# Query heads through a rank of 64 instead of a folded matrix, and the weight rounding moved to the output projections

**Profiler page.** The page is one execution under the profiler, slowest core; times in us unless marked ns, Lnnn a source line. Parts: engine busy times, 40 slices in busy tenths (PEclk is TensorE's granted clock), DMA queues, the critical chain, the costliest instruction groups (busy, mean ns, idle before and its releaser), DMA issues. The chain is left out here.

```text
span 1496.1 us, 17549 instructions
## 1 busy us (share of the span) xinstructions
PE 1272.3 (85%) x6296; PEld 959.9 (64%) x6312; DVE 1000.2 (67%) x1580; ACT 685.3 (46%) x1202; POOL 451.9 (30%) x348
## 2 busy tenths in 40 slices
PE   5999999879999995999866047599879999989799
PEld 4666666468886884788742035368768888568555
DVE  5898898859997336237858999627767545553456
ACT  2765565458886211702227333262245523441263
POOL 0454454467872003003009472300015520000000
PEclk9999999979999997996878568797989997999899
DMA  6333342132550002000050000100021102000201
GB/s 215 108 130 117 119 165 88 43 90 67 131 131 22 1 0 92 0 2 35 2 198 6 0 0 1 57 29 1 2 71 50 49 1 113 1 1 0 111 2 57
DMA packets 57536, 86.34 MB, mean 58 GB/s; under 512 B 21904, under 2 KB 40688, under 8 KB 54256
## 3 DMA queue, kind: packets, MB, share of 16 engines
q1 hardware_dynamic: 57456, 85.29, 17.2%
HBM read 74.76 MB, written 10.50 MB: 57 GB/s over the span
## 5 line engine op out<-in xcount | busy, mean ns | idle before, releaser
L666 POOL TENSOR_TENSOR roped<-roped,turned 128x512 f32<-128x512 f32 x96 | 125.9, 1333 | 143.1 <-DVE turned L610 143.1
L254 PE MATMUL PS<-ident,HN 128*128 128x128 f32 x192 | 40.1, 354 | 71.8 <-DVE HN L199 51.6
L1818 PE MATMUL PS<-ident,BIG 128*128 128x128 f32 x256 | 37.8, 312 | 73.4 <-DVE BIG L239 72.2
L430 PE MATMUL PS<-roped,wf 128*128 128x512 f32 x192 | 89.5, 610 | 12.5 <-POOL roped L666 12.5
L254 PEld LDWEIGHTS PS<-ident,HN 128*128 128x128 f32 x192 | 29.6, 181 | 87.1 <-DVE HN L199 43.7
L1818 PEld LDWEIGHTS PS<-ident,BIG 128*128 128x128 f32 x256 | 34.2, 162 | 78.7 <-issue 56.0
L610 DVE TENSOR_TENSOR roped<-PS,rope_q_sb 128x512 f32<-128x512 f32 x96 | 65.4, 681 | 19.0 <-PE PS L138 15.1
L430 PEld LDWEIGHTS PS<-roped,wf 128*128 128x128 f32 x192 | 35.0, 191 | 58.7 <-issue 31.0
L1235 POOL MEMSET BIG<- 128x4096 f32 x8 | 28.4, 3590 | 140.6 <-POOLq L948 110.0
L1896 ACT ACTIVATE f_hq<-PS,negm 128x512 bf16<-128x512 f32 x64 | 40.0, 690 | 66.8 <-PE PS L1818 66.8
L1805 PE MATMUL PS<-f_w,f_xq 128*128 128x512 bf16 x248 | 62.0, 405 | 9.1 <-ACT f_xq L265 8.3
(11 more groups left out here) (278 smaller groups left out, 3816.9 us busy)
## 6 DMA issues: line engine op xcount, KB each, us to landing
raw<-in_ffw SPq DMA_DIRECT2D x16, 1024.0 KB, 5.9
ternary<-tern SPq DMA_DIRECT2D x16, 512.0 KB, 3.0
f_w<-ternary SPq DMA_DIRECT2D x4, 2048.0 KB, 10.3
wa_raw<-in_wqk SPq DMA_DIRECT2D x20, 256.0 KB, 2.6
wq_raw<-in_wq SPq DMA_DIRECT2D x16, 256.0 KB, 5.7
kv<-in_ctx SPq DMA_DIRECT2D x32, 128.0 KB, 2.8
kt<-in_ctx SPq DMA_DIRECT2D x64, 64.0 KB, 2.8
wo<-in_wo SPq DMA_DIRECT2D x16, 256.0 KB, 3.4
```

Source lines behind the costliest of these rows:

```text
L254: last = pe.transpose(PS[:, banks[t % 2], c * P:(c + 1) * P], HN[:, t % 2, c * P:(c + 1) * P], ident[:, :])
L430: last = pe.matmul(PS[:, QA_BANK[j], :], wf[:, m, :], roped[:, m, j * HALF:(j + 1) * HALF], start=(m == 0), stop=(m == QC - 1))
L666: last_add = pool.tensor_tensor(roped[:, m, cols], roped[:, m, cols], turned[:, m, cols], ALU.add)
L1818: last = pe.transpose(PS[:, f, c * P:(c + 1) * P], hid[:, t, k * P:(k + 1) * P], ident[:, :])
```

**Timings so far.**

| what | value |
| --- | --- |
| median of 3 runs | 1498.56 us (1496.92 to 1504.78) |
| profiled execution, its own time | 1497.85 us |
| its span | 1496.1 us |
| PE busy | 1272.3 us (85%) |
| DVE busy | 1000.2 us (67%) |
| ACT busy | 685.3 us (46%) |
| POOL busy | 451.9 us (30%) |
| load of one raw weight piece, 1024 KB, issue to landing | 5.9 us |
| load of f_w, 2048 KB, issue to landing | 10.3 us |
| load of one head of wo, 256 KB, issue to landing | 3.4 us |

**Reference program.**

```python
# sublayer 0, for each of 16 heads h (K=128, D_CQ=384, R=64)
q_hk = (hidden_q @ Wq.T).reshape(Bv, Sv, H, K)
q_big = jnp.einsum('bshk,hkq->bshq', q_hk, w_kc_q)
q_big = _apply_rope(q_big, sin_q, cos_q)
q_r = jnp.einsum('bshq,hqr->bhsr', q_big, W_qr)
k_r = jnp.einsum('bld,hdr->bhlr', kv_r, W_kr)
scores = jnp.einsum('bhsr,bhlr->bhsl', q_r, k_r)
...
return ctx @ Wo.T
# four feed-forward weights of 2048 x 512
def weight_quant(w):
    scale = 1.0 / jnp.clip(jnp.mean(jnp.abs(w)), EPS, None)
    return jnp.clip(jnp.round(w * scale), -1.0, 1.0) / scale
```

**Patch.** The fold is gone. TensorE takes the first factor of a head (384 to 64, both token halves side by side in one PSUM bank) right behind the next head's projection, and the second factor (64 to 128) between the two compressions of the next head. The first stage keeps only the sums of absolutes of the weight pieces; clip, round and ternary of eight pieces each go into the two wide output projections, one piece after each of the parts 4 to 11. There the output weights come through a ring of six slots instead of being resident. Loops over heads are unrolled.

```diff
-                BIG_BANK = ((3, 4, 5), (6, 7, 2))
+                BIG_BANK = ((3, 4, 5), (6, 7, QR_BANK))
...
-                    def absorb(h, j):
-                        pe.wait_ge(rope_done, h * 2 + j + 1)
-                        for m in range(QC):
-                            last = pe.matmul(PS[:, QA_BANK[j], :], wf[:, m, :],
-                                             roped[:, m, j * HALF:(j + 1) * HALF],
-                                             start=(m == 0), stop=(m == QC - 1))
-                        last.then_inc(qa_done, 1)
-                    def fold(h, k):
...
+                    def compress(h, j, chunks):
...
+                        if h:
+                            pe.wait_ge(rope_prod, (h - 1) * 6 + 3 * j + 3)
...
+                    def to_rank(h):
+                        pe.wait_ge(wr_in[h % 2], (h // 2 + 1) * 32)
+                        pe.wait_ge(rope_done, h * 2 + 2)
+                        for m in range(QC):
+                            for j in range(2):
+                                ranked = pe.matmul(PS[j * R:(j + 1) * R, QR_BANK, :], wr[:, h % 2, m, :],
+                                                   roped[:, h % 2, m, j * HALF:(j + 1) * HALF],
+                                                   start=(m == 0), stop=(m == QC - 1))
+                        ranked.then_inc(qr_done, 1)
+                    def from_rank(h):
+                        pe.wait_ge(qr_copied, h + 1)
+                        for j in range(2):
+                            if h + 1 < H:
+                                pe.wait_ge(q_low_done, (h + 1) * 2 + j + 1)
+                            pe.matmul(PS[:, j, :], wk[j * R:(j + 1) * R, h % 2, :], qr[j * R:(j + 1) * R, :],
+                                      start=True, stop=True).then_inc(qa_done, 1)
+                    for h in range(H):
+                        project(h)
+                        if h:
+                            to_rank(h - 1)
+                        compress(h, 0, range(QC))
+                        if h:
+                            from_rank(h - 1)
+                        compress(h, 1, range(QC))
+                    to_rank(H - 1)
+                    from_rank(H - 1)
...
+                    for h in range(H):          # ScalarE
+                        split_wc(h)
+                        copy_q(h)
+                        if h + 1 < H:
+                            split_wq(h + 1)
+                        if h:
+                            copy_qr(h - 1)
+                        exchange(h, 0)
+                        if h:
+                            copy_qa(h - 1)
+                        absolutes(h)
+                        exchange(h, 1)
...
-                    def means(r):               # VectorE
-                    def round_piece(h, k):
...
+                    for h in range(H):
+                        low_wc(h)
+                        low_q(h)
+                        if h + 1 < H:
+                            low_wq(h + 1)
+                        products(h, 0)
+                        products(h, 1)
...
         def wide_output(...):
+                def in_turn(head, part, piece):
                     for h in range(H):
                         head(h)
                         if h % 4 == 3:
                             part(h // 4)
                     for n in range(H // 4, 2 * NT):
                         part(n)
+                        if n - H // 4 < PIECES:
+                            piece(n - H // 4)
+                @block.sync
+                def _(sp):
...
+                    for h in range(RING, H):
+                        if wv is not None:
+                            sp.wait_ge(fold_done, h - RING + 1)
+                        else:
+                            sp.wait_ge(w_low_done, h - RING + 1)
+                        sp.dma_start(wo[:, h % RING, :], wo_source(h)).then_inc(wo_in[h % RING], 16)
+                        if h == RING + 3:
+                            load(0)
+                            load(1)
+                    for i in range(PIECES):
+                        sp.wait_ge(tern_done, i + 1)
+                        sp.dma_start(ternary_pieces[first * FP + i], tern[:, :]).then_inc(tern_out, 16)
+                        if i + 2 < PIECES:
+                            load(i + 2)
...
+                    def piece(i):               # ScalarE
+                        act.wait_ge(round_done, i + 1)
+                        if i:
+                            act.wait_ge(tern_out, 16 * i)
+                        act.activation(tern[:, :], raw[:, i % 2, :], ACT.Identity, bias=negm[:, 0:1]
+                                       ).then_inc(tern_done, 1)
...
+                    def piece(i):               # VectorE
+                        n = first + i // FP
+                        dve.wait_ge(raw_in[i % 2], 16 * (i // 2 + 1))
+                        dve.tensor_scalar(raw[:, i % 2, :], raw[:, i % 2, :], wscale[:, n:n + 1], 1.0,
+                                          ALU.mult, ALU.min).then_inc(clip_done, 1)
+                        dve.wait_ge(clip_done, i + 1)
+                        dve.tensor_scalar(raw[:, i % 2, :], raw[:, i % 2, :], -1.0, MAGIC, ALU.max, ALU.add
+                                          ).then_inc(round_done, 1)
```

**Estimate beforehand.** A 14.4 us loop through compression, products, last add and first factor was to bound the first stage, ScalarE's series the projections' rounding parts. 38 us added, 32 removed: 1505 us, 8 times in 10 between 1483 and 1530.

**Outcome.** Change in run time: +1.1%.

The changed kernel took 1517.88 us (median of 9 runs, 1509.87 to 1523.72), the kernel before 1502.55 us in the same comparison (1495.76 to 1505.25). The ratio is 1.0106, with a 95% interval of 1.0086 to 1.0125: slower by about 15 us.

The account below looks back on a forecast made before the run.

Parts of the forecast that it names:

- The direction, slower: Whole kernel: predicted slower, 1505 us, with a chance of 0.44 for slower, 0.27 for within 0.5%, 0.29 for faster.
- 38 us added in the projections: Both wide output projections: 15 us each from rounding in series, plus about 8 us of queued weights in the first.
- 32 us saved in the first stage: First stage: 2.1 us saved in each of 15 head periods, from 16.5 us to 14.4 us.
- The series around a part: Both projections: about 7.6 us per part through ScalarE's order; eight parts, less 3 us slack, cost 15 us each.
- Weights behind 2 MB of raw pieces: First projection: the last output weights of the ring queue behind two 1 MB pieces, costing about 8 us.
- The loop: First stage, one head: compression 1.4 us, products and GpSimd's last add about 10 us, then first factor; 14.4 us.
- TensorE's own work in a period: First stage, one head after the change: TensorE's work put at 13.7 us, below the 14.4 us loop.
- Overlap of column tiles: First stage: products on two 64-column tiles overlap, first factor 2.8 us; without overlap the kernel takes over 1530 us.

**Why the prediction was right on the direction and short on the size.**

The main cause of the measured 15 us is the order in which the rounding was put into the two wide output projections. They became 21.7 and 19.7 us longer, while the first stage became 21.3 us shorter. The new ternary stood ahead of ScalarE's next high copy, and two raw pieces of 1 MB stood ahead of urgent output weights in the DMA queue. With ScalarE's ternary one part later and these two raw pieces loaded behind the last output weights, and nothing else changed, both projections were back at their old lengths (100.6 and 94.3 us, before the change 100.6 and 94.2), and the kernel took 1475.38 us against 1501.34 of the kernel before.

- **The direction, slower: right, and for the reason given.** The prediction was 1505 us (1483 to 1530), with 38 us added in the projections and 32 us saved in the first stage. Measured were 1517.88 us, and in the traces 41.4 us added and 21.3 us saved. The forecast was 6 us over the kernel before, the measured difference is 15 us; another 4 us of the distance to 1505 is the kernel before's own median, 1498.56 us when the forecast was made and 1502.55 in the comparison.
- **The series around a part: right.** I had put high copy, low part, residual, clip, round and ternary in series through ScalarE's order at 7.6 us for a part on average (the terms as I listed them add up to 7.4). The trace shows 6.7 and 7.9 us, 7.3 on average, against 5.44 us of TensorE. It made the parts of the first projection 13.9 us longer, where I had said 15. Moving only the ternary in ScalarE's order brought them back to 87.9 us, although VectorE and ScalarE did the same work: the cost was the series, not the amount of work.
- **Weights behind 2 MB of raw pieces: right in the first projection (8 us said, 7.8 us later start measured), missed in the second.** I had named the queue alone; in the first projection it made a wait of 5.4 us, and the rest is mostly the half clock that TensorE was granted for about 4 us after it, so a part of the agreement is luck. For the second projection the prediction had no such term and gave no reason. TensorE waited 3.8 us there for output weights, and then ran about 5 us at a granted clock of 0.50 (1.2 GHz): the second part started 12.0 us after the first, 5.9 us more than before the change. With the raw pieces loaded later this projection alone was 7.4 us shorter. This missing term is why the second projection lost 19.7 us where I had said 15; the first lost 21.7 where I had said 23.
- **The first stage: the step that failed was the size of the saving, 2.1 us in each of 15 periods.** The loop was the one named (compression, products, last add, first factor), but I put it at 14.4 us (its terms add up to 14.2) and it takes 15.16 us in thirteen of fifteen periods: the two compression chunks up to the first product 1.80 us (once 2.16) instead of 1.4, and products with the last add and its handover 10.6 instead of 10. The mean period was 16.6 us before and 15.3 us after, so 1.3 us were saved in each, 19.9 us in the fifteen. TensorE's own work in a period, put at 13.7 us, was 13.8.
- **Where the saving came from.** I had spread the old period over all heads. In the trace before, three heads of four took 15.9 us and every fourth, which rounds between the mean and its products, 18.5 to 18.8 us. The kernel before with VectorE's clip and round cut to one column reached the attention 12.4 us earlier. So more than half of the 21.3 us can be had by taking VectorE's rounding away alone; the other 9 us belong to the rank of 64, its order and what else the change moved, which no run separates.
- **Overlap of column tiles: right.** From 32 short products of a later layer I had inferred that products on different columns overlap, and put the first factor at 2.8 us. It took 2.79 us. On the full array it took 5.39 us, a head 17.55 us, and the kernel 1554.63 us.

The Trainium skill, TensorEngine Tiling (Array Packing), section Key Properties, says that different tiles can execute their weight loads and matmuls in parallel. By that rule the products of the two token halves run side by side, and the trace agrees: their twelve matmul halves took 2.79 us, against 5.39 us on the full array.

A remainder stays open. The stretch between the two projections, whose instructions the change leaves alone, took 738.3 us before and 739.8 us after, and from 737.7 to 746.0 us over the traces of the edited kernels. Its mean granted clock was 0.82 in the two longest (744.2 and 746.0 us) and 0.83 in the others, so its length goes with the clock. What makes the clock differ there is not shown.

**What to carry to other kernels.**

Work that is moved into another engine's idle time has to be placed in that engine's order so that the next thing the bottleneck needs stands ahead of it: here the same ternary cost 14 us in one place of ScalarE's order and nothing one place later. The wait is not the whole price either: behind waits of 5.4 and 3.8 us TensorE was at half clock for another 4 to 5 us. Before prefetched data is put on a queue, ask which urgent loads stand behind it in that queue, and issue the bulk only after them. An average period hides a slow head in four; look at the single periods before dividing a stage by its number of heads.

**What the runs showed of the hardware.**

- With the three products of one column tile (six halves) ahead of the three of the other in the program, TensorE still overlapped them: twelve halves of 512 columns took 3.67 us, against 2.79 us when the tiles alternate and 5.39 us on the full array. The starts, in pairs from the third on, fit products of the second tile that began while three halves of the first, ahead of them in the program, had not.
- In the second projection TensorE ran at a granted clock of 1.00 in the 2 us before its wait of 3.8 us and at 0.50 for about 5 us after it. Successive matmuls of rounded parts started 0.43 us apart there and 0.227 us apart once the granted clock was 1.00. In the first projection the granted clock was 0.50 for about 4 us after a wait of 5.4 us.
- VectorE's product of two SBUF operands of 128x512 took 1.42 to 1.52 us where GpSimd was adding beside it and 0.68 us in the four places of the trace before where it was not (one of them at 189.34 us), and its clip of 128x2048 took 2.29 us beside GpSimd in the first stage and 1.27 to 1.28 us in the projections, where GpSimd was idle.
- With 2 MB of raw pieces queued among the output weights, a 256 KB head of weights took a median of 8.9 us to land in the first projection; with those pieces queued behind the output weights it took 3.7 us, and before the change, in an earlier stage, 3.4 us.
